# K projected for two key blocks at once, as products of 512 columns

## What was changed

K is projected for a pair of blocks (512 keys) in two slots: the first slot makes its output columns 0 to 255, the second 256 to 511, each in products of 512 moving columns that cross two neighbouring places of the ring. Then two slots make V, one for each block of the pair. The context ring grows from two to four blocks and kt from two blocks to two pairs. The first two blocks of batch 0 keep the old K product. The scores read the queries in place out of qf, and the copy q_now goes. The loads and splits of the context run further ahead; the stores that blank the slots and the exchange of the local heads move within the queue; `mixed` is laid over `p2t`, and `spare` goes.

```diff
+RING = 4
+PAIRS = BLK // 2
+TPP = 2 * TPB
...
-        ctx_hi = place("ctx_hi", [P, 2, C * SB], F32R)
-        ctx_lo = place("ctx_lo", [P, 2, C * SB], F32R)
+        ctx_hi = place("ctx_hi", [P, RING, C * SB], F32R)
+        ctx_lo = place("ctx_lo", [P, RING, C * SB], F32R)
...
-        kt = place("kt", [P, 2, C, SB], F32)
+        kt = place("kt", [P, 2, C, 2 * SB], F32)
...
+        def split_behind(n, t):
+            b = t // 2 + 3
+            if t % 2 or (b >= BLK and n == NB - 1):
+                return None
+            return (n, b) if b < BLK else (n + 1, b - BLK)
...
             def load_ctx(n, b):
-                wait(sp, v_done, n * T + TPB * (b - 1))
-                sp.dma_start(ctx_raw[:, b % 2, :], ctx_t[n, b]).then_inc(ctx_in[b % 2], 16)
+                wait(sp, v_done, n * T + TPB * (b - RING + 1))
+                sp.dma_start(ctx_raw[:, b % RING, :], ctx_t[n, b]).then_inc(ctx_in[b % RING], 16)
...
-            def queries(n):
-                wait(dve, s_done, n * T)
-                dve.wait_ge(qf_ready, n + 1)
-                nc.vector.tensor_copy(q_now[:, :, :], qf[:, :, bass.ds(n * L, L)]).then_inc(q_now_ready, 1)
...
+            def take_k(n, pair, half):
+                wait(dve, s_done, n * T + TPP * (pair - 1))
+                for i in range(2):
+                    m = 2 * half + i
+                    dve.wait_ge(k_done, n * 2 * BLK + C * pair + m + 1)
+                    nc.vector.tensor_scalar(kt[:, pair % 2, m, :], ps_proj[i][:, :], bk_col[:, m:m + 1], None, ALU.add
+                                            ).then_inc(k_ready, 1)
...
+            def project_k(n, pair, half):
+                pe.wait_ge(ctx_split, n * BLK + 2 * pair + 2)
+                both = slice(2 * pair % RING, 2 * pair % RING + 2)
+                for i in range(2):
+                    if half:
+                        pe.wait_ge(k_ready, n * 2 * BLK + C * pair + i + 1)
+                    else:
+                        pe.wait_ge(v_ready, n * T + TPP * pair - 1 + i)
+                    cols = slice((2 * half + i) * P, (2 * half + i + 1) * P)
+                    k = 0
+                    for c in range(C):
+                        rows = slice(c * SB, (c + 1) * SB)
+                        for w, z in ((wk_hi, ctx_hi), (wk_hi, ctx_lo), (wk_lo, ctx_hi)):
+                            last = mm(ps_proj[i][:, :].rearrange("p (b s) -> p b s", b=2), w[:, c, cols],
+                                      z[:, both, rows], start=k == 0, stop=k == 3 * C - 1)
+                            k += 1
+                    last.then_inc(k_done, 1)
...
             def scores(n, t):
+                pair, rows = t // TPP, slice((t % TPP) * P, (t % TPP + 1) * P)
+                queries = slice((n * T + t) // T * L, ((n * T + t) // T + 1) * L)
+                pe.wait_ge(qf_ready, (n * T + t) // T + 1)
+                pe.wait_ge(k_ready, 2 if n == 0 and t < TPB else n * 2 * BLK + C * (pair + 1))
...
-                        last = mm(ps_s[k][:, g, :], kt[r, b % 2, g, rows], q_now[r, g, :], start=True, stop=True,
+                        last = mm(ps_s[k][:, g, :], kt[r, pair % 2, g, rows], qf[r, g, queries], start=True, stop=True,
...
             def batch(n, first):
                 for t in range(first, AFTER):
-                    b = t // 2 + 1
+                    pair, piece = (t + 2) // TPP, (t + 2) % TPP
...
-                    project_v(n, b) if t % 2 else project_k(n, b)
+                    if n == t == 0:
+                        project_k_block(1)
+                    elif piece < 2:
+                        project_k(n, pair, piece)
+                    else:
+                        project_v(n, 2 * pair + piece - 2)
```

More of the change, by code:

```diff
@@ L63, in program @@
         wv_lo = place("wv_lo", [P, C, D], F32R)
-        q_now = place("q_now", [P, G, L], F32)
         qf = place("qf", [P, G, NB * L], F32)
@@ L67, in program @@
         v_scaled = place("v_scaled", [P, 2, D], F32)
-        ctx_hi = place("ctx_hi", [P, 2, C * SB], F32R)
-        ctx_lo = place("ctx_lo", [P, 2, C * SB], F32R)
-        ctx_raw = place("ctx_raw", [P, 2, C * SB], F32, at["ctx_lo"])
-        kt = place("kt", [P, 2, C, SB], F32)
+        ctx_hi = place("ctx_hi", [P, RING, C * SB], F32R)
+        ctx_lo = place("ctx_lo", [P, RING, C * SB], F32R)
+        ctx_raw = place("ctx_raw", [P, RING, C * SB], F32, at["ctx_lo"])
+        kt = place("kt", [P, 2, C, 2 * SB], F32)
         e_sb = place("e_sb", [P, 2, H * L], F32)
-        spare = place("spare", [P, 3 * 1024], F32)
         wqkv = place("wqkv", [P, C, 3 * D], F32)
@@ L87, in program @@
         o2 = place("o2", [P, D], F32)
-        mixed = place("mixed", [P, D], F32)
         cur = place("cur", [P, D], F32)
@@ L117, in program @@
         bo_row = place("bo_row", [P, D], F32, at["o2"])
+        mixed = place("mixed", [P, D], F32, at["p2t"])
         w1_sb = [place(f"w1_{i}", [P, C, F], F32, at["wk_hi"] + 2 * i * 4 * C * F) for i in range(3)]
@@ L173, in program @@
             "x0_in", "x_in", "wk_in", "wv_in", "wq_in", "consts_in", "late_in", "wqkv_in", "wo_in", "bo_in"))
-        ctx_in = [sem("ctx_in0"), sem("ctx_in1")]
+        ctx_in = [sem(f"ctx_in{i}") for i in range(RING)]
         masks, consts_set = sem("masks"), sem("consts_set")
@@ L179, in program @@
             "var_ready", "rstd_ready", "xn_ready", "xt_done", "xt_ready"))
-        q_done, qf_ready, wkv_split, q_now_ready = (sem(n) for n in (
-            "q_done", "qf_ready", "wkv_split", "q_now_ready"))
+        q_done, qf_ready, wkv_split = sem("q_done"), sem("qf_ready"), sem("wkv_split")
         x_biased, v2_zeroed = sem("x_biased"), sem("v2_zeroed")
@@ L268, in _ @@
                 load_ctx(0, b)
-                if b == 3:
+                if b == RING:
                     sp.dma_start(wo_sb[:, :, :], wo.rearrange("(c p) n -> p c n", p=P)).then_inc(wo_in, 16)
                     sp.dma_start(wqkv[:, :, :], wqkv_t.rearrange("(c p) n -> p c n", p=P)).then_inc(wqkv_in, 16)
-                blank_tile(b)
-                if b >= BLK - 2:
-                    blank_tile(b - BLK + 2)
+                if b >= RING:
+                    blank_tile(b)
+                    blank_tile(b - RING)
             for n in range(1, NB):
[L276 to L282, removed]
+                for b in range(BLK):
+                    load_ctx(n, b)
                     blank_tile(n * BLK + b)
-                blank_tile(n * BLK + BLK - 1)
+                local_heads(n - 1)
             def load_up(s, e, arrived):
@@ L360, in split_low @@
                 wait(pool, ctx_high, n * BLK + b + 1)
-                nc.gpsimd.tensor_tensor(out=ctx_lo[:, b % 2, :], in0=ctx_raw[:, b % 2, :],
-                                        in1=ctx_hi[:, b % 2, :].bitcast(F32), op=ALU.subtract
+                nc.gpsimd.tensor_tensor(out=ctx_lo[:, b % RING, :], in0=ctx_raw[:, b % RING, :],
+                                        in1=ctx_hi[:, b % RING, :].bitcast(F32), op=ALU.subtract
                                         ).then_inc(ctx_split, 1)
@@ L381, in batch @@
             def batch(n, first):
-                if first < 0:
-                    split_low(n, 0)
                 for t in range(first, AFTER):
                     scale_v(n, t)
-                    if t % 2 == 0 and t // 2 + 2 < BLK:
-                        split_low(n, t // 2 + 2)
+                    split_low(*split_behind(n, t)) if split_behind(n, t) else None
                     if first < 0 and t in (AT_WO // 2 - 1, AT_X2_IN // 2 - 1):
@@ L407, in _ @@
             split_low(0, 1)
+            split_low(0, 2)
             batch(0, 0)
@@ L470, in split_high @@
             def split_high(n, b):
-                act.wait_ge(ctx_in[b % 2], (n * (BLK // 2) + b // 2) * 16 + 16)
-                wait(act, v_done, n * T + TPB * (b - 1))
-                nc.scalar.activation(ctx_hi[:, b % 2, :], ctx_raw[:, b % 2, :], ACT.Copy).then_inc(ctx_high, 1)
+                act.wait_ge(ctx_in[b % RING], (n * (BLK // RING) + b // RING) * 16 + 16)
+                wait(act, v_done, n * T + TPB * (b - RING + 1))
+                nc.scalar.activation(ctx_hi[:, b % RING, :], ctx_raw[:, b % RING, :], ACT.Copy).then_inc(ctx_high, 1)
             def local_exp(n):
@@ L496, in batch @@
             def batch(n, first):
-                if first < 0:
-                    split_high(n, 0)
                 for t in range(first, AFTER):
@@ L502, in batch @@
                         take_x2(n - 1)
-                    if t % 2 == 0 and t // 2 + 2 < BLK:
-                        split_high(n, t // 2 + 2)
+                    split_high(*split_behind(n, t)) if split_behind(n, t) else None
                     if first < 0 and t == AT_S // 2:
@@ L510, in _ @@
             split_high(0, 1)
+            split_high(0, 2)
             batch(0, 0)
@@ L579, in split_weights, with take_k_block @@
                                             ALU.subtract).then_inc(wkv_split, 1)
-            def queries(n):
```

(55 more changed lines are left out.)

## The program it belongs to

```python
def xattn(queries, keys, values, Wq, bq, Wk, bk, Wv, bv, Wo, bo):   # N, L, S = 4, 128, 2048; H, D = 16, 32
    q = (queries @ Wq + bq).reshape(N, L, H, D)
    k = (keys @ Wk + bk).reshape(N, S, H, D)
    v = (values @ Wv + bv).reshape(N, S, H, D)
    sm = einsum('nlhd,nshd->nlhs', q, k) / sqrt(D)
    sm = softmax(sm, axis=1)
    attn = einsum('nlhs,nshd->nlhd', sm, v).reshape(N, L, H * D)
    return attn @ Wo + bo

x = x + xattn(layernorm(x), ctx, ctx, Wq, bq, Wk, bk, Wv, bv, Wo, bo)
x = x + local_attn(layernorm(x), w_qkv, b_qkv)      # halves of 64 tokens, 16 heads
x = x + ffn(layernorm(x), Wr, br, W1, b1, W2, b2)   # top-1 of 8 experts, hidden 1024
```

## Baseline

| what | value |
|---|---|
| median of 3 runs | 815.4 us (815.1 to 818.35) |
| the profiled execution | 819.63 us, span 817.9 us |
| TensorE busy, whole span | 753.4 us (92%) |
| TensorE busy, 220 to 400 us | 179.93 of 180 us, granted clock 1.00 |
| ScalarE / VectorE busy, 220 to 400 us | 126.09 / 100.83 us |
| GpSimd busy, 220 to 400 us | 47.07 us |
| share of the chain: K products, V products | 23%, 21% |
| share of the chain: scores, weighing | 9%, 8% |

### Its profile

The page is one execution under the profiler, slowest core; times in us unless marked ns, Lnnn a source line. Parts: engine busy times, 40 slices in busy tenths (PEclk is TensorE's granted clock), DMA queues, the critical chain, the costliest instruction groups (busy, mean ns, idle before and its releaser), DMA issues.

```text
span 817.9 us, 20067 instructions
## 1 busy us (share of the span) xinstructions
PE 753.4 (92%) x8112; PEld 629.0 (77%) x8112; DVE 390.1 (48%) x781; ACT 408.3 (50%) x2111; POOL 176.3 (22%) x144
## 2 busy tenths in 40 slices
PE   3999999999999999999999999999947429999986
PEld 3888888879788888878888887888835328768664
DVE  5455455464566455556554564664532622322221
ACT  1368667774668777547777864687760100000000
POOL 4024224231223322212323221232210020000000
PEclk9999999999999999999999999999967758999998
DMA  8161122011121401112231111134009369999800
GB/s 296 53 257 54 55 81 100 28 54 53 53 77 55 126 32 54 52 53 59 73 105 53 53 53 54 51 81 105 2 1 340 124 174 358 331 375 361 306 8 4
DMA packets 42155, 94.19 MB, mean 115 GB/s; under 512 B 13006, under 2 KB 13006, under 8 KB 42064
## 3 DMA queue, kind: packets, MB, share of 16 engines
q1 hardware_dynamic: 40768, 89.77, 32.9%
q0 software_dynamic: 1296, 3.15, 1.6%
HBM read 71.90 MB, written 22.32 MB: 115 GB/s over the span
## 4 chain that ended last, share of the span: by engine, by line
PE 86%; issue 6%; ACT 3%; DMA 2%; DVE 1%; POOL 1%; POOLq 0%; SPq 0%; ACTq 0%
PE ps_proj L927 23%; PE ps_proj L941 21%; PE ps_s L958 9%; PE ps_pv L972 8%; PE ps_s L1145 7%; PE ps_pv L1156 7%; ACT e_sb L465 3%; PE ps_m L1043 3%; PE ps_m L1026 2%; PE ps_m L903 2%; PE ps_m L993 1%; DMA ctx_raw<-in_ctx_t 1%; DMA slots<-x_row,slot_i 1%; PE ps_m L1063 1%; PE ps_m L1032 1%
## 5 line engine op out<-in xcount | busy, mean ns | idle before, releaser
L465 ACT ACTIVATE e_sb<-ps_s,nmax 128x128 f32<-128x128 f32 x1024 | 358.3, 401 | 178.5 <-DVE nmax L609 178.5
L465 ACT ACTIVATION_READ_ACCUMULATOR e_sb<-ps_s,nmax 128x1 f32 x1024 | 246.8, 241 | 0.0
L609 DVE TENSOR_REDUCE nmax<-ps_s 128x4 f32<-128x512 f32 x256 | 159.0, 684 | 77.7 <-PE ps_s L958 77.7
L376 POOL TENSOR_TENSOR v_scaled<-v_raw,rz 128x512 f32<-128x512 f32 x64 | 68.0, 1063 | 435.8 <-issue 249.5
L927 PE MATMUL ps_proj<-ctx_hi,wk_hi 128*128 128x256 f32 x512 | 148.9, 291 | 6.5 <-POOL ctx_lo L361 6.5
L927 PE MATMUL ps_proj<-ctx_lo,wk_hi 128*128 128x256 f32 x512 | 145.6, 284 | 0.0
L927 PE MATMUL ps_proj<-ctx_hi,wk_lo 128*128 128x256 f32 x512 | 145.5, 284 | 0.0
L927 PEld LDWEIGHTS ps_proj<-ctx_hi,wk_hi 128*128 128x128 f32 x512 | 98.9, 193 | 10.1 <-POOL ctx_lo L361 7.0
L941 PE MATMUL ps_proj<-wv_hi,ctx_hi 128*128 128x512 f32 x256 | 104.2, 407 | 0.0
L941 PE MATMUL ps_proj<-wv_lo,ctx_hi 128*128 128x512 f32 x256 | 99.8, 390 | 0.0
L941 PE MATMUL ps_proj<-wv_hi,ctx_lo 128*128 128x512 f32 x256 | 99.7, 390 | 0.0
(11 more groups left out here) (128 smaller groups left out, 674.0 us busy)
## 6 DMA issues: line engine op xcount, KB each, us to landing
w<-in_w SPq DMA_DIRECT2D x18, 2048.0 KB, 9.1
slots<-x_row SPq DMA_DIRECT2D x32, 513.0 KB, 6.5
ctx_raw<-in_ctx_t SPq DMA_DIRECT2D x32, 512.0 KB, 4.1
xs<-slots SPq DMA_DIRECT2D x9, 513.0 KB, 4.8
wqkv<-in_wqkv_t SPq DMA_DIRECT2D x1, 3072.0 KB, 15.8
b<-in_b SPq DMA_DIRECT2D x9, 256.0 KB, 10.8
wkv_raw<-in_wk SPq DMA_DIRECT2D x1, 1024.0 KB, 7.5
wq_sb<-in_wq SPq DMA_DIRECT2D x1, 1024.0 KB, 9.5
```

What stands on the lines that cost most here:

```text
L376: nc.gpsimd.tensor_tensor(out=v_scaled[:, t % 2, :].rearrange("p (h d) -> p h d", d=DH), in0=v_raw[:, t % 4, :].rearrange("p (h d) -> p h ...
L465: last = nc.scalar.activation(e_sb[:, t % 2, h * L:(h + 1) * L], ps_s[k][:, g, :], ACT.Exp, bias=nmax[:, t % 2, h:h + 1], scale=1.0, accum ...
L609: nc.vector.tensor_reduce(nmax[:, t % 2, :].rearrange("p (g k) -> p k g", k=G)[:, k, :], ps_s[k][:, :, :], AX, ALU.max, negate=True).then_ ...
```

## Expected

TensorE was taken to bound the stretch from about 50 to 560 us. Wider products for 30 K blocks would give 6.0 to 7.8 us; 6.9 was taken off 815.4 us, giving 808.5 us, range 805.5 to 812.0.

## Measured

Change in run time: -0.41%.

The change makes the kernel a little faster: 813.88 us (median of 20 runs, 809.51 to 816.47) against 817.12 us before (median of 20 runs, 813.02 to 818.94). The ratio is 0.9959 with a 95% interval of 0.9943 to 0.9975, and the medians lie 3.2 us apart where 6.9 us were forecast.

The account below looks back on a forecast made before the run.

Parts of the forecast that it names:

- TensorE bounds the attention, and wide K products save time: From about 50 to 560 us TensorE is the limit; 30 K visits of 5.94 us each save 0.26, together 7.8 us.
- How much of it passes the next scores: ScalarE's exponentials let 0.20 us per K slot through, 0.26 with local attention; lower bound 6.0 us, 6.9 taken.
- Hidden, if VectorE is idle by then: After a pair's second K half, VectorE's copy ends at +0.80 us, before the scores start at +1.09.
- The strongest way to end slower: VectorE late in 15 K-to-scores handovers, about 0.9 us each, gain only 6.0: 822.9 us; slower by over 0.5%: 0.04.

## Looking back

### Why the prediction was half right

**TensorE bounds the attention, and wide K products save time: right.** The kernel runs its attention at TensorE's pace. With K made in products of 512 columns a visit to K went from 5.94 to 5.69 us. With only the width put back, and the new order and its wait kept, the kernel took 820.53 us against 817.77 before the change.

**How much of it passes the next scores: right.** The work goes in slots, one for each tile of 128 keys, from scores to scores. The forecast was 0.20 us for each K slot in which ScalarE's exponentials set the next scores and 0.26 us for those that also carry local attention. The slots gave 0.20 and 0.23 to 0.29 us, 6.5 us in sum over the attention, where 6.0 to 7.8 had been bounded and 6.9 taken. That ScalarE is the floor of the slots without local attention is read from the traces (the scores start 0.14 to 0.15 us after the last exponential, in V slots before the change and in K and V slots after it); no run tested it.

**"Hidden, if VectorE is idle by then": this step failed.** The scores of a pair of key blocks now follow straight behind the second half of its K, in 15 handovers from K to scores, and the sum had no term for VectorE being late with its copy of K in any of them. In 14 the scores never waited for it. In tile 7 of batch 0 they did: a layernorm stood ahead of the copy of K, held up 2.88 us by GpSimd, which subtracted a context block before it made the inverse root. TensorE stood still for 2.07 us and then ran about 3.4 us at the 1.2 GHz level. This one place took back about 3.2 of 6.3 us of the attention, and it is the main cause of the small gain. Two kernels that take it away in different manners show it in the traces: over the stretch that holds the attention, the kernel with the layernorm one slot later is 6.34 us faster than before the change and the one with GpSimd's subtraction one tile later 6.31 us, and the change by itself 3.16.

**What the whole times say of that wait is less.** With the layernorm moved the kernel took 812.55 us against 817.77 before the change (ratio 0.9932), with the subtraction moved 813.45 against 819.17 (0.9930), and the change by itself had 0.9959. But the kernel in which GpSimd made the root before its subtraction kept a wait of 1.90 us and the low clock and took 812.91 against 817.77 (0.9942). So the gains are 5.2 and 5.7 us without the wait and 3.2 and 4.9 us with it: the same direction, with intervals that overlap, and by 0.4 to 2.5 us and not by 3.2. With a second layernorm put into such a handover, and so two waits, the ratio was 0.9982. The traces show where the two can part: from the last scatter of the rows to the end, the three kernels whose clock had fallen in the attention took 152.5 to 152.7 us and the four others 155.9 to 156.6. Those four have a stretch at clock 0.50 of 34.1 us in place of 30.7 (it begins between 637 and 647 us) and one more of 3.4 us near 790 us, behind an idle of TensorE of 2.34 us that all seven have. With one trace of each kernel it stays open whether this hangs together with the clock in the attention.

**The strongest way to end slower named the right place and the wrong size.** It had all 15 handovers exposed at 0.9 us each. One was exposed, at 2.05 us, with a fall of the clock behind it that the forecast had no term for (1.6 us against the same slot undisturbed). The 0.9 us for each was worked out from no row.

**The time itself.** The forecast of 808.5 us missed 813.88 by 5.4 us. Of these, 3.7 us are the gain (6.9 against the 3.2 us between the medians), and 1.7 us the starting point: the gain was subtracted from the median of 3 runs, 815.4 us, and 20 runs of the kernel before gave 817.12. Of the 3.7 us the wait explains up to 3.2, as far as the whole time follows the attention, and the choice of 6.9 where the slots gave 6.5 another 0.4.

**What was to be seen in the trace of before.** The layernorm with its wait of 2.88 us for GpSimd lay in tile 7 already, where it cost nothing (102.24 us in the trace of the kernel before). The pieces were at hand: which tiles get a second K half (3, 7, 11) and where the layernorms sit (tiles 1, 4 and 7).

**Open.** Behind two of these waits (1.81 and 2.07 us) the clock did not fall, behind three of 1.90 to 2.07 us it did. What decides it was not tried. A part of 0.4 us is left too: in the kernels without the wait the slots without local attention have a pitch of 7.86 to 7.88 us, in those with it and wide products 7.85 or 7.86.

### What to carry to other kernels

When a reordering puts a consumer straight behind its producer, list for every such place what else stands in the queue of the engine between them, once for each stage of the program: the one odd iteration with side work decides, not the usual one. Look one engine further as well, since an in-order queue waits for what another engine does first. And if a small operation of VectorE runs long, look at what GpSimd does at the same moment before putting it earlier.

### What the runs showed of the hardware

- VectorE's tensor_scalar from SBUF to SBUF (128x512, f32) takes 0.55 us, and 2.58 or 2.59 us when it starts 0.07 us after a GpSimd tensor_tensor of 2.37 us (two cases, in the kernel with the root ahead of the subtraction). The copies of K and V out of PSUM don't show this: in the kernel with the layernorm moved, 15 copies of K that started while GpSimd subtracted took 0.69 to 0.75 us, as did the 49 with no subtraction beside them.
- With TensorE idle for 1.90 to 2.07 us the granted clock fell to 0.50 behind three waits and stayed at 1.00 behind two of 1.81 and 2.07 us. Where it fell, it stood at 0.50 for about 3.4 us and the next slot took 1.6 us more. An idle of 2.34 us near 790 us, the same in all seven traces, was followed by 0.50 in four and by 1.00 in three.
- fp32r products with new weights each time start every 0.120 us at 256 columns and every 0.227 us at 512.
